# Matching matrix of the target fetch on ScalarE, one group ahead, with later keeping of gathered rows

## The edit

ScalarE makes the matching matrix instead of VectorE, as relu(1 - |d - lane|), in two operations with a bfloat16 tile `away` between them, and does so at turn T for group T+1. The factor in `keep_turn` goes from 100 to 104, so that the last gathered group is kept at turn 106 and not at turn 102. The rings `red` and `s_src` go from 8 to 11 groups, `s_src` moves into the large field `big`, and the turns of spreading and closing run as far as `spread_turns` asks.

```diff
 def keep_turn(g):
-    return 2 + (g - EARLY) * 100 // (NG - 1 - EARLY) if g >= EARLY else 0
+    return 2 + (g - EARLY) * 104 // (NG - 1 - EARLY) if g >= EARLY else 0
...
-    assert turns == sorted(turns) and turns[-1] < NQ + 2 and max(t - q for q, t in enumerate(turns)) <= SPREAD - 2
+    assert turns == sorted(turns) and max(t - q for q, t in enumerate(turns)) <= SPREAD - 2
...
-SPREAD = 8
+SPREAD = 11
...
-        red, s_src = (sb(n, [P, SPREAD, TILES, HEADS]) for n in ("red", "s_src"))
+        red = sb("red", [P, SPREAD, TILES, HEADS])
...
+        away, away_ready = sb("away", [P, TILES * P], BF16), sem("away_ready")
+        minus_lane, lane_ready = sb("minus_lane", [P, 1]), sem("minus_lane_ready")
...
         @block.scalar
         def _(act):
+            def onehots(q, s, i):
+                act.wait_ge(dl_in[s], 16 * (i + 1))
+                if again(q, 1):
+                    act.wait_ge(onehotT_ready, q)
+                nc.scalar.activation(away[:], dl_all[:, s, :], ACT.Abs, bias=minus_lane[:]).then_inc(away_ready, 1)
+                act.wait_ge(away_ready, q + 1)
+                if again(q, 2):
+                    act.wait_ge(hdst_made, QUAD * (q - 1))
+                nc.scalar.activation(onehotT[:, s % 2, :, :].rearrange("p k e -> p (k e)"), away[:], ACT.Relu,
+                                     bias=c.ones[:, 0:1], scale=-1.0).then_inc(onehotT_ready, 1)
...
-            pipeline(act, NQ, [(1, mix_tile(copy_qT), NM), (3, mix_tile(squares), NM), (0, relu), (0, keep),
-                               (0, spread_s_src, NQ + 2), (0, fetch_cuts)], R, straight=NQ)
+            act.wait_ge(lane_ready, 1)
+            pipeline(act, NQ, [(-1, onehots), (1, mix_tile(copy_qT), NM), (3, mix_tile(squares), NM), (0, relu), (0, keep),
+                               (0, spread_s_src, turns[-1] + 1), (0, fetch_cuts)], R, straight=NQ)
...
+            V.tensor_scalar(minus_lane[:], c.lane[:], -1.0, None, ALU.mult).then_inc(lane_ready, 1)
...
-            def onehots(q, s, i):
-                dve.wait_ge(dl_in[s], 16 * (i + 1))
-                if again(q, 2):
-                    dve.wait_ge(hdst_made, QUAD * (q - 1))
-                V.tensor_scalar(onehotT[:, s % 2, :, :].rearrange("p k e -> p (k e)"), dl_all[:, s, :], c.lane[:],
-                                None, ALU.is_equal).then_inc(onehotT_ready, 1)
...
-            pipeline(dve, NQ, [(0, onehots), (0, mix_tile(normalise_q), NM), (3, mix_tile(add_residual), NM),
-                               (0, close, NQ + 4), (1, score), (0, find_cuts)], R, straight=NQ)
+            pipeline(dve, NQ, [(0, mix_tile(normalise_q), NM), (3, mix_tile(add_residual), NM),
+                               (0, close, turns[-1] + 3), (1, score), (0, find_cuts)], R, straight=NQ)
```

More of the change, by code:

```diff
@@ L897, in mix_tile, with score_edges_and_mix @@
     return run
-def score_edges_and_mix(nc, c, wparts, hrows, htab, mtab, attr_parts, dlrows, src, block_row, tile_row, alpha, msg, mix,
+def score_edges_and_mix(nc, c, wparts, hrows, htab, mtab, attr_parts, dlrows, src, block_row, tile_row, alpha, s_src, msg, mix,
                         ksum, b_out, qtab, xntab, ytab, ss, keytab, key_rows, cuttab, cut_rows, cut, cuts_within):
@@ L2012, in build @@
         build_constants(nc, c)
-        edge_words, low_words = 2 * NS + ET + SLOTS * HEADS + RL // 2 + 1 + SG * 5 * P, max(NT * HX, NT * AW, 2 * RL)
+        edge_words, low_words = 2 * NS + ET + SLOTS * HEADS + RL // 2 + 1 + SG * 5 * P + SPREAD * TILES * HEADS, max(NT * HX, NT * AW, 2 * RL)
         w1_words, acc_words = EXPERTS * KC * HIDDEN, NT * AW
@@ L2024, in build @@
         cut_rows = pieces.take(SG * P, BF16).rearrange("p (g n) -> p g n", g=SG)
+        s_src = pieces.take(SPREAD * TILES * HEADS).rearrange("p (q k h) -> p q k h", q=SPREAD, k=TILES)
         block_row, tile_row = (pieces.take(SG * P, I32)[0:1] for _ in range(2))
@@ L2054, in build @@
                 mix_weights(nc, c, io["w_out"], mix, ksum)
-                score_edges_and_mix(nc, c, wparts, hrows, htab, mtab, attr_parts, dlrows, src, block_row, tile_row, alpha, msg,
+                score_edges_and_mix(nc, c, wparts, hrows, htab, mtab, attr_parts, dlrows, src, block_row, tile_row, alpha, s_src, msg,
                                     mix, ksum, io["b_out"], qtab, xntab, ytab, ss, keytab, key_rows, cuttab, cut_rows, cut, cuts_within)
```

## The program it belongs to

```python
xn = _layernorm(x)                                   # 6250 x 256
h = (xn @ W.T).reshape(n, 8, 32)
h_src, h_dst = h[src], h[dst]                        # 100000 edges, sorted by dst
alpha = einsum('ehd,hd->eh', h_src, a_src) + einsum('ehd,hd->eh', h_dst, a_dst)
enc = relu(edge_attr @ edge_W.T + edge_b).reshape(-1, 8, 32)
alpha = alpha + sum(enc * h_dst, axis=-1)
alpha = where(alpha >= 0, alpha, 0.2 * alpha)
...                                                  # softmax by dst, sum of h_src * attn by dst
...                                                  # + linear attention of xn, norm, top 2 of 8 experts
```

## Where the time went without the edit

| what | value |
|---|---|
| median of three | 2947.12 us |
| profiled execution, time / span | 2950.55 / 2948.8 us |
| TensorE busy | 2327.4 us, 79% |
| VectorE busy | 1963.8 us, 67% |
| ScalarE busy | 945.7 us, 32% |
| GpSimd busy | 1160.4 us, 39% |
| granted TensorE clock, mean | 0.911 |

### Profiler output for the unedited kernel

The page is one execution under the profiler, slowest core; times in us unless marked ns, Lnnn a source line. Parts: engine busy times, 40 slices in busy tenths (PEclk is TensorE's granted clock), DMA queues, the critical chain, the costliest instruction groups (busy, mean ns, idle before and its releaser), DMA issues. The chain is left out here.

```text
span 2948.8 us, 49885 instructions
## 1 busy us (share of the span) xinstructions
PE 2327.4 (79%) x10496; PEld 1656.7 (56%) x10497; DVE 1963.8 (67%) x4279; ACT 945.7 (32%) x2390; POOL 1160.4 (39%) x1086
## 2 busy tenths in 40 slices
PE   2888577786777777626999999652699999999997
PEld 1555355564555555414666666442466776677765
DVE  6445589988887998888888888684234334433343
ACT  5445244443444444423333333210111111111111
POOL 4067577777777777111111110067121111211121
PEclk9999789988998999958999999755799999999998
DMA  6779688899988888306888888586122222222221
GB/s 163 253 244 301 225 260 276 283 291 272 294 279 269 285 277 280 88 0 193 266 270 270 267 267 260 169 280 235 42 35 34 33 33 33 34 34 33 33 35 24
DMA packets 301578, 532.17 MB, mean 180 GB/s; under 512 B 48063, under 2 KB 183036, under 8 KB 288684
## 3 DMA queue, kind: packets, MB, share of 16 engines
q1 hardware_dynamic: 227596, 287.51, 31.6%
q0 software_dynamic: 58736, 135.68, 19.2%
q10 hardware_dynamic: 15152, 108.04, 9.4%
HBM read 346.81 MB, written 184.23 MB: 180 GB/s over the span
## 5 line engine op out<-in xcount | busy, mean ns | idle before, releaser
L544 POOL DMA_INDIRECT msg<-htab,big x784 | 772.6, 986 | 337.9 <-issue 236.3
L1016 PE MATMUL banks<-big,onehotT 128*128 x1760 | 521.1, 422 | 57.9 <-DVE eprod L1127 57.4
L1444 PE MATMUL banks<-msg,onehot 128*128 128x264 f32 x1760 | 463.2, 395 | 0.0
L1879 POOL DMA_INDIRECT out<-big,node x105 | 163.3, 1555 | 708.0 <-DVE big L1984 700.8
L1016 PEld LDWEIGHTS banks<-big,onehotT 128*128 128x128 f32 x1760 | 326.6, 206 | 128.1 <-issue 79.7
L1932 PE MATMUL banks<-w,big 128*128 x1680 | 381.5, 380 | 2.4 <-DVE big L1975 2.4
L1910 PE MATMUL banks<-big 128*128 x840 | 379.8, 595 | 0.4 <-issue 0.2
L1051 ACT ACTIVATE enc<-banks 128x528 f32<-128x528 f32 x440 | 268.1, 609 | 333.5 <-PE banks L1010 246.2
L1932 PEld LDWEIGHTS banks<-w,big 128*128 128x128 f32 x1680 | 320.3, 191 | 90.9 <-issue 52.4
L1127 DVE TENSOR_TENSOR eprod<-banks,enc 128x528 f32<-128x528 f32 x440 | 304.8, 704 | 94.4 <-PE banks L1016 62.8
L1444 PEld LDWEIGHTS banks<-msg,onehot 128*128 128x128 f32 x1760 | 300.7, 190 | 69.8 <-issue 0.6
(11 more groups left out here) (322 smaller groups left out, 2679.5 us busy)
## 6 DMA issues: line engine op xcount, KB each, us to landing
msg<-mtab SPq DMA_DIRECT2D x440, 264.0 KB, 3.5
mtab<-msg ACTq DMA_DIRECT2D x98, 1056.0 KB, 5.5
dl_all<-dlrows SPq DMA_DIRECT2D x110, 256.0 KB, 6.4
big<-xs SPq DMA_DIRECT2D x105, 132.5 KB, 2.1
msg<-htab,big POOLq DMA_INDIRECT x784, 4.2
big<-in_w1t SPq DMA_DIRECT2D x8, 1024.0 KB, 10.9
w<-in_w2t SPq DMA_DIRECT2D x8, 1024.0 KB, 12.1
att_cols<-attr_parts SPq DMA_DIRECT2D x330, 24.0 KB
```

The source lines that it names most:

```text
L544: nc.gpsimd.indirect_dma_start(msg[:, slot, k, :], None, htab, bass.IndirectOffsetOnAxis(ap=src[:, t:t + 1], axis=0)).then_inc(gathered, 16)
L1016: last = nc.tensor.matmul(hdst_ps[b][:, e, :], onehotT[:, s % 2, 2 * k + e, :], hrows[:, bass.ds(blk[k], 1), :].rearrange("p o n -> p (o n)"),
L1444: last = nc.tensor.matmul(bank(mine[k]), onehot[:, s, 2 * k + e, :], msg[:, s, 2 * k + e, :], start=False, stop=(e == 1), skip_group_check ...
```

## Forecast, written ahead of the run

The prediction took ScalarE as the bound: 2.15 us of passes against 1.2 us of slack made 8.05 + 0.95 = 9.0 us a turn, about 103 us over 108 turns; 2947 + 98 = 3045 us, range 2995 to 3090.

## Timing with the edit

Run time went up by 8.6%.

The kernel after the change takes 3205.06 us (median of 4 runs, 3192.18 to 3207.93), the kernel before 2946.81 us (median of 4, 2946.22 to 2953.04); the ratio is 1.0863, with a 95% interval of 1.083 to 1.0896. The profiled execution after the change has a span of 3202.1 us.

What follows compares the result with a forecast made beforehand.

Steps and rivals of the forecast that it cites:

- VectorE does not bound the turn once the comparison is gone, ScalarE does: In the edge-scoring stage, VectorE loses a 0.78 us comparison each turn and ScalarE becomes the bound, about 9.0 us a turn.
- Two passes cost 2.15 us a turn: On ScalarE in the scoring stage, two passes over 128x1024 at about 1.03 us each, with the wait between, take 2.15 us.
- Of the 2.7 us a turn that ScalarE waits before its ReLUs, 1.2 us will give way to the passes: In the scoring stage, ScalarE idles 2.7 us a turn on TensorE and VectorE; 1.2 us or less is slack.
- The other half of the same step: In the scoring stage, waits are longer at TensorE's lower clock, which may add a little; no size was given.
- the forecast's 98 us: Whole kernel: about 103 us over 108 turns, clock and shortened tail each a little, net 98 us added to 2947.
- the 9.0 us that the forecast had reached without the clock: Scoring stage: a turn goes from 8.05 us by 0.95 us to about 9.0 us, with GpSimd then waiting.
- The three waits of 0.5 us: Between a turn's four ReLUs on ScalarE, three waits of about 0.5 us are TensorE round trips no other order removes.
- The way to the other side: Scoring stage: ScalarE's waits swallow the passes, turns reach the gathers' 7.74 us, time about 2925 us; chance of faster 0.11.
- The later keeps give a little back at the end: Stage's tail: keeping the last group at turn 106 could remove four turns, about 30 us, less some 7 us for closes.

## Afterwards

### Why the forecast had the direction and missed the size

The main cause of the loss is where the two ScalarE passes stand, not that ScalarE makes the matrix: with the same two passes put one by one between the ReLUs of a turn, the kernel took 2926.84 us, against 3205.06 us with both in front of the four ReLUs. There they join the store, the register loads and the spread copies in one piece of 6.3 us from one ReLU's start to the next one's (802.51 to 808.83 us). TensorE, which may run one encoding ahead, stands still for over 4 us in it; over the stage it stood still for a ReLU for 3.47 us a turn, where it had been 1.33 us. After the pause the clock is at its lower level, and two fetches take 1.96 us each instead of 1.05 us. At least about 109 of the 258 us go through this clock; the other 149 us were still there with TensorE's pauses filled and the passes in the same place.

- *VectorE does not bound the turn once the comparison is gone, ScalarE does.* Right. VectorE's busy time in 800 us fell from 704.34 to 501.44 us, and the turns became longer, 10.38 us and not 8.05. This holds for the place that the change gave the passes, not for their amount.
- *Two passes cost 2.15 us a turn, worked out as 1.03 us each from a slope between 528 and 7039 columns.* Too small: they take 1.147 and 1.144 us and with the idle time before them 2.46 us a turn. Both passes have the same width, so no run here shows whether the slope or the fixed part was off. The Trainium skill, page "ScalarE: Activation LUTs", section "What ACT_TABLE_LOAD costs", puts an ACTIVATE with a bias read through a 128x1 pointer at about 280 ns + 0.833 ns a column, 1133 ns for 1024 columns as an estimate; the trace's 1144 ns agrees. The ReLU from which the forecast started is called without a bias.
- *Of the 2.7 us a turn that ScalarE waits before its ReLUs, 1.2 us will give way to the passes, and only three round trips of 0.5 us stay.* This is the step that failed, and it failed most. The wait grew from 2.71 to 2.95 us a turn, 1.45 us more than reckoned: passes that stand ahead of all four ReLUs fill none of the waits between them. The other half of the same step was TensorE's clock, which was to add "a little" and got no term in the sum; the granted clock in the stage fell from 0.92 to 0.82, and at the lower of the two levels, 1.2 GHz, a ReLU waits three times as long for its encoding (1.59 us instead of 0.5). With 20 products a turn that keep TensorE busy in the pause, and nothing changed on ScalarE, the clock was 0.97, the wait 1.80 us, the turn 9.31 us and the kernel 3096.17 us: at least about 109 of the 258 us are the clock's, the largest single part of what the forecast's 98 us left out. That turn lies near the 9.0 us that the forecast had reached without the clock. The Trainium skill, page "TensorE: Matmul & The Clock Gate", section "What's actually happening", says that the array is throttled by default and that activity releases it; the traces agree, the slow fetches follow a pause of 4.19 us, and with the pauses filled the clock rose from 0.82 to 0.97.
- *The three waits of 0.5 us are a floor that no other order removes.* Wrong. With one pass behind ReLU 0 and one behind ReLU 2 the whole wait is 1.00 us a turn, since a pass runs while TensorE makes an encoding. The way to the other side that the forecast had named, turns of 7.74 us at the gathers' pace and 2925 us, is that kernel nearly to the microsecond (7.76 us, 2926.84 us), but it takes another place for the passes than the change gave them.
- *The later keeps give a little back at the end.* They gave nothing here: with the passes and the former keeps the kernel took 3204.0 us. They shorten the way from the last store to the last spread copies from 67.8 to 39.6 us, but the last store comes 29.2 us later: with turns of over 10 us the gathers are not what the end waits for (GpSimd waited 223.3 us for stores), and only the number of turns times their length counts. With the later keeps alone and the matrix on VectorE it took 2947.98 us, the same as before.

Together, in the stretch from 400 to 1200 us: a turn went from 8.06 to 10.60 us, by 2.46 us for the passes and 0.24 us for more waiting, less about 0.2 us in smaller items. The forecast was 2.15 us for the passes less 1.2 us for waits that would go.

### What to carry to other kernels

Before moving work to an engine that looks one third busy, see what stands beside it in that engine's order: work that another engine waits behind costs its full length, and a pause that it lengthens can, as here, halve TensorE's clock for the burst that follows, while the same work, one piece at a time in waits that exist anyway, can be free, as it was here. Count a wait as slack only where the new work can stand inside it. Where a longer pause of TensorE can't be avoided, read the price of the clock from rows at both levels before summing, and try filling the pause.

### What the hardware showed that was not expected

- Useless products can pay: 20 more of them a turn, 207.3 us of busy time from 400 to 1200 us, made the kernel 109 us faster, through the clock (0.82 to 0.97).
- ScalarE's queue can go ahead with a transfer and the register work behind it while a pass is still running. With separated passes the store that stands behind ReLU 3 is issued at 806.46 us, before ReLU 3 starts at 806.88 us. This is not so in every turn: where ReLU 3 had to wait for its encoding, both start together, as at 890.26 us in the same kernel and at 802.51 us in the changed one. The idle time before the spread copies fell, from 137.3 / 75.5 = 1.82 us a turn to 141.8 x 4 / 413 = 1.37 us.
- A piece of 2.3 us on ScalarE in the middle of a turn cost 134 us more than two pieces of 1.14 us with a ReLU between (3064.7 and 2930.7 us).
